# Graph preparation, first convolution and the recurrence of length one as one program of twenty slots

## The diff under test

`setup`, `l0_gnn` and `l0_lstm` become one function, `front`, with one program. It has 20 slots. Slot i does the first product of group i, the second of group i-1, the third of i-2, the fourth of i-3, and the length-one cell of group i-4; the preparation of the edges is cut into steps, one in each of the slots 4 to 14. Each convolution stage has one PSUM bank and one SBUF buffer instead of two. The weights come in eight pieces, each for two slots, and are rounded one slot's part at a time. The length-one cells all use the second half of the PSUM banks; the cells of the other lengths run after the slots, in the order of before. The square root of the degrees moves from ScalarE to GpSimd, and the logarithm of the edge weights to the start of the next program. `X` and `whole` are loaded after the slots, because the raw weights and the preparation's tiles lie in their place.

```diff
-                    setup(nc, m, xt, adj, gnn_w, lstm_w, vecs, bg0, bg1, src, dst)
-                    l0_gnn(nc, m, xt, late_w)
-                l0_lstm(nc, m, x, whole_w)
+                front(nc, m, at0, x, xt, adj, gnn_w, lstm_w, whole_w, late_w, vecs, bg0, bg1, src, dst)
...
-        for i in range(NG // 2):
-            for q in range(2):
-                self.add(1, i, 0, q, 2)
+        for i in range(NG):
+            self.add(1, i, 0, 1, 0)
...
+        xw, h, hw, xts = gates[:, 0, 0, :], gates[:, 0, 1, :], gates[:, 0, 2, :], fc
+        lraw = early("lraw", [128, LSTM_COLS])
+        late_raw = early("late_raw", [128, LATE_COLS])
...
+        CHUNK, LATE_CHUNK = LSTM_COLS // NG, LATE_COLS // NG
+        CHUNKS = (0, 1, 4, 5, 6, 7, 8, 9, 10, 11, 12, 13, 14, 15, 2, 3)
+        SETUP_BANK = 5
+        SLOTS = NG + 4
...
+            @block.gpsimd
+            def _(pool):
+                def cut_weights(i):
+                    w, l = chunk(i)
+                    pool.wait_ge(w_hi, i + 1)
+                    nc.gpsimd.tensor_tensor(m.lstm[:, LO, w], lraw[:, w], f32(m.lstm[:, HI, w]), ALU.subtract)
+                    nc.gpsimd.tensor_tensor(m.late[:, LO, l], late_raw[:, l], f32(m.late[:, HI, l]),
+                                            ALU.subtract).then_inc(w_lo, 1)
+                def cut_state(c):
+                    hi_, lo_ = in_H(c)
+                    pool.wait_ge(h_hi, c.no + 1)
+                    nc.gpsimd.tensor_tensor(lo_, cols(c, hf[:, c.q, 0:c.n]), f32(hi_), ALU.subtract).then_inc(H_done, 1)
...
+                for i in range(SLOTS):
+                    if live(i, 0):
+                        cut_weights(i)
...
+                    if live(i, 4):
+                        cut_state(order[i - 4])
...
+            @block.vector
...
+                def edges(i):
+                    if i == 4:
+                        v.wait_ge(edges_in, 4 * 16)
...
+                    if i == 5:
+                        for t in range(ET):
+                            chain(vec.tensor_scalar(perm[:, t, :], keyrow[:, :], keycol[:, t:t + 1], None, ALU.is_lt,
+                                                    ALU.add, accum_out=rank[:, t:t + 1]), wait=False)
+                        for k in range(2):
+                            for t in range(ET):
+                                chain(vec.tensor_scalar(bcast[:, k, t, :], ones[:, :], colf[:, k, t:t + 1], None, ALU.mult),
+                                      wait=k == 1 and t == ET - 1)
...
+                for i in range(SLOTS):
+                    if live(i, 3):
+                        g = i - 3
+                        v.wait_ge(H_hi, g + 1)
+                        take_lo(nc, H[:, LO, g, :], ps[:, 3, :], H[:, HI, g, :], relu=True).then_inc(H_lo, 1)
+                    if live(i, 0):
+                        cast_weights(i)
+                    if live(i, 4):
+                        c = order[i - 4]
+                        v.wait_ge(gate_act, c.gate0 + 2)
+                        vec.tensor_tensor(cell[:, c.q, :], gates[:, c.q, 0, :], gates[:, c.q, 2, :],
+                                          ALU.mult).then_inc(cell_done, 1)
+                    if live(i, 2):
+                        g = i - 2
+                        v.wait_ge(prod[2], g + 1)
...
+                        with_bias(hw, ps[:, 2, :], bg1b).then_inc(hw_ready, 1)
+                    if live(i, 4):
+                        state(order[i - 4])
+                    edges(i)
+                    if live(i, 0):
+                        v.wait_ge(prod[0], i + 1)
...
+                        with_bias(xw, ps[:, 0, :], bg0b).then_inc(xw_ready, 1)
...
+            @block.tensor
...
+                for i in range(SLOTS):
+                    if live(i, 3):
+                        g = i - 3
+                        pe.wait_ge(hw_ready, g + 1)
+                        wait(pe, H_lo, g)
+                        for b, w in enumerate(group4(hw)):
+                            last = nc.tensor.matmul(ps[:, 3, b::GB], w, adj_t, start=True, stop=True)
+                        last.then_inc(prod[3], 1)
+                    if live(i, 4):
...
+                        from_x(order[i - 4])
+                    if live(i, 2):
...
+                        mm_each(nc, ps[:, 2, :], h, w1).then_inc(prod[2], 1)
+                    if live(i, 1):
+                        g = i - 1
+                        pe.wait_ge(xw_ready, g + 1)
...
+                        mm_each(nc, ps[:, 1, :], xw, adj_t).then_inc(prod[1], 1)
+                    if live(i, 0):
...
+                        mm_each(nc, ps[:, 0, :], xts[:, i % 2, :], w0).then_inc(prod[0], 1)
+                    edges(i)
...
+            @block.sync
+            def _(sp):
+                def weights(u):
+                    a, n = CHUNKS[2 * u] * CHUNK, 2 * CHUNK
+                    sp.dma_start(lraw[:, a:a + n], lstm_w[:, a:a + n]).then_inc(w_in[u], 16)
+                    a, n = 2 * u * LATE_CHUNK, 2 * LATE_CHUNK
+                    sp.dma_start(late_raw[:, a:a + n], late_w[:, a:a + n]).then_inc(w_in[u], 16)
+                sp.dma_start(m.gnn[:, :], gnn_w).then_inc(gnn_in, 16)
+                sp.dma_start(xts[:, 0, :], xtd[:, 0, :]).then_inc(landed[0], 16)
+                sp.dma_start(bg0b[:, :], bg0.partition_broadcast(128)).then_inc(bias_in, 16)
+                sp.dma_start(bg1b[:, :], bg1.partition_broadcast(128)).then_inc(bias_in, 16)
+                sp.dma_start(xts[:, 1, :], xtd[:, 1, :]).then_inc(landed[1], 16)
+                sp.dma_start(m.vec[:, :], vecs).then_inc(vec_in, 16)
+                weights(0)
+                weights(1)
...
+                nc.scalar.activation(m.loga[:, :], m.loga[:, :], ACT.Ln, bias=m.eps_log[:, 0:1]).then_inc(logged, 1)
```

More of the change, by code:

```diff
@@ L521, in __init__ @@
         self.tanh_at = tanh_at
-        first = (2 * i + q) * size // GB
+        first = i if p == 1 else (2 * i + q) * size // GB
         self.groups = range(first, first + size // GB)
@@ L560, in __init__ @@
             for i in range(self.turns(p)):
-                self.add(p, i, 0, 0, 0 if held else 1)
+                self.add(p, i, 0, 0, 0)
                 if held:
@@ L585, in sb, with sem, early @@
             return ctx.enter_context(nc.sbuf_tensor(name, shape, dt))
+        def sem(name):
+            return ctx.enter_context(nc.semaphore(name))
+        place = [at0]
+        def early(name, shape, dt=F32):
+            t = nc.alloc_sbuf_tensor_at(name, shape, dt, offset=place[0])
+            place[0] += -(-4 * math.prod(shape[1:]) // 32) * 32
+            return t
         gates = sb("gates", [128, 2, 4, 512])
@@ new lines, in front @@
+        row_i = early("row_i", [128, E], I32)
+        col_i = early("col_i", [128, 2, ET], I32)
+        rowf = early("rowf", [128, E])
+        colf = early("colf", [128, 2, ET])
+        ones = early("ones", [128, 128])
+        node = early("node", [128, 1])
+        rank_no = early("rank_no", [128, E])
+        edge_no = early("edge_no", [128, ET])
+        keyrow = early("keyrow", [128, E])
+        keycol = early("keycol", [128, ET])
+        rank = early("rank", [128, ET])
+        sorted_row = early("sorted_row", [128, 2, E])
@@ new lines, in front @@
+        onehot = early("onehot", [128, 2, E])
+        dste = early("dste", [128, ET, 128])
+        edge_adj = early("edge_adj", [128, ET])
+        anorm = early("anorm", [128, 2, 128])
+        sums = early("sums", [128, 4])
+        dinv = early("dinv", [128, 1])
+        power = early("power", [128, 1])
+        half = early("half", [128, 128])
+        assert place[0] <= at0 + 4 * (B * D + WHOLE_COLS)
+        gnn_in, bias_in, vec_in, edges_in, x_landed = [sem(f"in_{n}") for n in ("gnn", "bias", "vec", "edges", "x")]
@@ new lines, in front @@
+        w_in = [sem(f"in_w{u}") for u in range(NG // 2)]
+        landed = [sem(f"in_xt{u}") for u in range(2)]
+        prod = [sem(f"a_prod{s}") for s in range(4)]
+        xw_ready, h_ready, hw_ready, H_hi, H_lo, w_hi, w_lo, lbias_made = [sem(f"a_{n}") for n in (
+            "xw", "h", "hw", "H_hi", "H_lo", "w_hi", "w_lo", "lbias")]
+        made, dv, pe_s, rooted, chained = sem("su_made"), sem("su_dv"), sem("su_pe"), sem("su_root"), sem("su_chain")
+        gate_prod, gate_act, parts, cell_done, tanh_done, h_raw, h_hi, h_done, H_done = [sem(f"b_{n}") for n in (
+            "gate_prod", "gate_act", "parts", "cell", "tanh", "h_raw", "h_hi", "h", "H")]
@@ L595, in l0_lstm @@
         ps = m.ps
-        gate_prod, gate_act, parts, cell_done, tanh_done, h_raw, h_hi, h_done, H_done = [
-            ctx.enter_context(nc.semaphore(f"b_{n}")) for n in (
-                "gate_prod", "gate_act", "parts", "cell", "tanh", "h_raw", "h_hi", "h", "H")]
         cells = Cells()
-        order = cells.order
+        order, by = cells.order, cells.by
+        later_cells = order[NG:]
         W = m.lstm[:, :, :].rearrange("a k (p w g c) -> a k p w g c", p=SKIPS, w=2, g=4)
```

(254 more changed lines are left out.)

388 lines of the change are left out of this document (49 added, 339 removed).

## What the kernel has to compute

```python
# x: [64, 128, 128] (batch, node, feature), adj: [128, 128]
def _L0_gnn_ref(x, adj, Wg0, bg0, Wg1, bg1, Wih, Whh, bih, bhh):
    h = relu(einsum('ts,bsh->bth', adj, x @ Wg0 + bg0))
    h = relu(einsum('ts,bsh->bth', adj, h @ Wg1 + bg1))
    for p in range(1, 5):                      # recurrences of length 1, 2, 3, 4
        nw = 128 // p
        wins = h[:, :nw * p, :].reshape(64 * nw, p, 128)
        last = _lstm_last(Wih[p - 1], Whh[p - 1], bih[p - 1], bhh[p - 1], wins)
        h = h.at[:, arange(nw) * p + (p - 1), :].set(last.reshape(64, nw, 128))
    return h
# L1 needs dinv = rsqrt(degrees of adj + eye); L2 needs log(adj[src, dst] + 1e-8)
# and, for each of the 256 edges, its source and destination nodes (src, dst)
x = layernorm(x + L0(x, adj)); x = layernorm(x + L1(x, adj))
x = layernorm(x + L2(x, src, dst, adj)); x = layernorm(x + L3(x, adj, adj))
```

## Where the time went without the edit

| quantity | value |
|---|---|
| median of three executions | 858.91 us |
| the profiled execution's own time | 859.65 us |
| its span in the trace | 857.9 us |
| busy: TensorE matmul (PE), weight load (PEld) | 765.2 us (89%), 644.0 us (75%) |
| busy: VectorE (DVE), ScalarE (ACT), GpSimd (POOL) | 545.6, 451.6, 210.4 us |
| TensorE clock granted, mean | 0.955 of full speed |
| moved by DMA | 17.54 MB, a mean of 20 GB/s |

### Profiler output for the unedited kernel

How to read it: one execution, slowest core, us unless ns; L and a number is a source line. 1 busy time by engine, 2 the same in 40 slices (tenths; PEclk the granted TensorE clock), 3 DMA queues, 4 the chain that set the end, 5 groups by cost and what they waited for, 6 DMA issues and landing times. The chain is left out here.

```text
span 857.9 us, 12485 instructions
## 1 busy us (share of the span) xinstructions
PE 765.2 (89%) x4589; PEld 644.0 (75%) x4589; DVE 545.6 (64%) x1371; ACT 451.6 (53%) x796; POOL 210.4 (25%) x341
## 2 busy tenths in 40 slices
PE   2999988999999999488596799899799999999995
PEld 1899766889998888355332677688688999999994
DVE  4466698777777676699676678598613434343433
ACT  1233786676777556255575576545544444434441
POOL 1033353221110010766101477233301010101011
PEclk9799999999999999699997899999989999999998
DMA  4321700000000000000000000000000000000001
GB/s 154 93 76 42 219 6 1 1 0 1 2 1 1 0 1 1 0 1 0 1 0 0 1 2 1 1 2 2 1 1 1 26 13 26 13 25 13 25 13 50
DMA packets 14909, 17.54 MB, mean 20 GB/s; under 512 B 1408, under 2 KB 10368, under 8 KB 14720
## 3 DMA queue, kind: packets, MB, share of 16 engines
q1 hardware_dynamic: 14848, 16.74, 6.5%
HBM read 12.54 MB, written 4.19 MB: 20 GB/s over the span
## 5 line engine op out<-in xcount | busy, mean ns | idle before, releaser
L686 ACT ACTIVATE gates<-ps,lbias 128x512 f32<-128x512 f32 (+1 forms) x252 | 145.9, 637 | 19.5 <-PE ps L112 13.7
L628 POOL TENSOR_TENSOR H<-hf,H 128x512 fp32r<-128x512 f32 (+1 forms) x36 | 55.3, 1535 | 205.3 <-DVE H L706 205.3
L110 PE MATMUL ps<-H,lstm 128*128 128x512 f32 (+1 forms) x252 | 94.9, 377 | 7.5 <-ACT gates L686 5.4
L112 PE MATMUL ps<-H,lstm 128*128 128x512 f32 (+1 forms) x252 | 93.9, 373 | 0.0
L111 PE MATMUL ps<-H,lstm 128*128 128x512 f32 (+1 forms) x252 | 93.5, 371 | 0.0
L1439 ACT ACTIVATE f_h<-ps 128x512 f32<-128x512 f32 x96 | 57.3, 597 | 67.6 <-PE ps L112 64.3
L699 DVE TENSOR_TENSOR hf<-gates,tanc 128x512 f32<-128x512 f32 (+1 forms) x72 | 59.9, 833 | 38.8 <-ACT tanc L675 31.1
L131 DVE TENSOR_TENSOR f_a<-ps,f_a 128x512 fp32r<-128x512 f32 x32 | 22.1, 692 | 88.3 <-ACT f_a L124 88.3
L675 ACT ACTIVATE tanc<-cell 128x512 f32<-128x512 f32 (+1 forms) x72 | 42.1, 585 | 59.1 <-DVE cell L732 55.8
L110 PEld LDWEIGHTS ps<-H,lstm 128*128 128x128 f32 x252 | 48.1, 191 | 19.3 <-ACT gates L686 7.0
L1402 PE MATMUL ps<-whole,f_h 128*128 128x128 f32 x512 | 59.9, 275 | 0.7 <-ACT f_h L1439 0.7
(11 more groups left out here) (224 smaller groups left out, 1848.3 us busy)
## 6 DMA issues: line engine op xcount, KB each, us to landing
xt<-in_xt SPq DMA_DIRECT2D x16, 256.0 KB, 2.7
out<-f_res SPq DMA_DIRECT2D x32, 128.0 KB, 1.9
lraw<-in_lstm_w SPq DMA_DIRECT2D x1, 2048.0 KB, 9.3
late_raw<-in_late_w SPq DMA_DIRECT2D x1, 768.0 KB, 4.2
whole<-in_whole_w SPq DMA_DIRECT2D x1, 576.0 KB, 4.1
gnn<-in_gnn_w SPq DMA_DIRECT2D x1, 192.0 KB, 2.3
row_i<-in_src SPq DMA_DIRECT2D x1, 128.0 KB, 4.1
row_i<-in_dst SPq DMA_DIRECT2D x1, 128.0 KB, 3.9
```

The costliest lines, as they stand in the source:

```text
L110: nc.tensor.matmul(out, wh, xh, start=start, stop=False)
L112: return nc.tensor.matmul(out, wl, xh, start=False, stop=stop)
L628: nc.gpsimd.tensor_tensor(lo_, cols(c, hf[:, c.q, 0:c.n]), f32(hi_), ALU.subtract).then_inc(H_done, 1)
L686: nc.scalar.activation(gates[:, c.q, g, 0:c.n], ps[:, 4 * c.q + g, 0:c.n], ACT.Tanh if g == 2 else ACT.Sigmoid, bias=m.lbias[:, col:col + ...
```

## On the chip

Faster: a run takes 3.1% less time than it did.

The kernel with the change took 832.43 us (median of four executions, 831.02 to 832.90), the kernel before 858.80 us (four executions, 857.20 to 859.82). The ratio is 0.9691, with a 95% interval of 0.9676 to 0.9705: 26.4 us less. The profiled execution took 831.02 us, with a span of 829.3 us.

A forecast was written before the change was run, and what follows sets the result against it. VectorE narrowly sets the slot at 6.5 us; filling until 21 us, twelve slots of some 78 us and 15.5 us of draining start length two near 114.5 instead of 132.5 us. The 18 us saved give 841 us, range 833 to 849.

The forecast's parts named there:

- The step that failed: In a full slot VectorE needs 6.3 us, 6.5 us with semaphores, and narrowly sets the slot; twelve take some 78 us.
- VectorE's waiting on GpSimd in the edge steps: In the slots the edge step follows the new state, so about 1.2 us is added to VectorE's time per slot.
- the first bias sum: On VectorE at the front's start: waits only for weights, inputs and biases, until 10 us instead of 25.66 us.
- the end of the filling: The four filling slots, partly at the low clock, end near 21 us.
- The draining slots: The four slots after the twelve full ones take 15.5 us.
- TensorE's first length-two product: After the draining slots, the length-two cells start near 114.5 us in the changed kernel.
- The point of comparison: Start of length two before the change: near 132.5 us, from 160 gate products by 136 us, 16 more than 144.
- TensorE's share of a slot: In a full slot: 3.6 us for four products, 2.3 us for nine gate products, some 0.3 us with edges; about 6 us.
- The later stages: After the front they stay as they are, but for a logarithm and its table load.
- The logarithm at the next program's start: With its table load, the only change expected in the later stages; no size given.
- The way to a slower kernel: In twelve full slots TensorE, waiting for VectorE through single buffers, falls to low clock: 12 us each, 907 us; slower 0.04.

## Afterwards

### Why the prediction was wrong in size

The direction held: it said faster, by 18 us, with 841 us and a range of 833 to 849 us. The measured 832.43 us lies 0.6 us under the range.

**The main cause of the outcome.** The gain comes from work that had a stage to itself and now runs in the idle time of other engines. The preparation had been a VectorE chain of 11.93 us in 23.5 us with TensorE busy for 5.80 us. The convolution filled TensorE (51.19 of 53 us), and the length-one cells filled VectorE (39.91 of 41 us). In the changed kernel one stretch of 73 us holds 72.87 us of TensorE and 68.02 us of VectorE. Taking the overlap away again shows it: with the preparation put back ahead of the slots the kernel lost 7.1 us, with the cells put behind them 11.7 us, and with both 20.9 us (by the ratios to the kernel before, which make the whole gain 26.6 us on that chip; by the profiled spans 10.5, 13.4 and 22.8 of 28.6 us), although that last kernel still was one program with no barriers between the stages and with weights in pieces. About 5.7 us remain for all that this kernel keeps. How these divide among the barriers, the loads and the rest was not tried.

The Trainium skill, Perfetto Trace Analysis, Optimization Strategy, says that a kernel whose most-contended engine changes over time may gain from interleaving those regimes. The trace agrees: with the stretches of different full engines interleaved, VectorE reached its first new state of length two at 111.3 us instead of 139.2 us.

**The step that failed.** A full slot is one in which all the kinds of work run, the four products of the convolution, a length-one cell and, in most, a step of the preparation. The prediction took VectorE to need 6.3 us in it, 6.5 us with semaphores, and so to set the slot above TensorE's "about 6 us". A slot took 6.05 us, and VectorE was busy for about 5.6 us of it (68.02 of 73 us). Twelve slots took 72.6 us instead of 78 us, which is 5.4 us of the miss. The term that was too large is VectorE's waiting on GpSimd in the edge steps (those of the preparation), taken as 1.2 us a slot. With the edge step moved ahead of the new state, away from GpSimd's subtraction, ten groups of its instructions took 4.62 us instead of 12.55 us: 7.9 us over eleven slots, 0.72 us each.

That move shortened the slots by only 0.09 us each, although it did not free VectorE of all its waiting: some 3.5 us of it came back in the cell's product and in a rounding of weights. TensorE sets most slots. One without an edge product takes 5.68 us there (56.12 to 61.80 us, by the starts of the fourth products), and with all edge steps taken out of the slots it takes 5.67 us, with VectorE busy for 51.45 of 68 us. Twelve of 5.68 us make 68.2 us. The edge steps' products add, by their starts in the changed kernel, 1.73 us (42.60 to 44.33 us), 0.44, 0.45 and 0.56 us, so TensorE accounts for about 71.3 of the 72.6 us. Most of the rest is VectorE's: slots 5, 6 and 7 took 6.01, 6.24 and 7.65 us, and 5.77, 5.68 and 7.41 us with the edge step moved, while the other nine agree within 0.04 us. So VectorE held TensorE back in three slots, by 1.0 us in all, and not in every slot.

**The start and the end of the slots.** The prediction put the first bias sum at 10 us and the end of the filling at 21 us. It began at 7.89 us, 0.4 us after the first piece of weights had landed, and slot 4 began at 18.65 us: 2.4 us better. The draining slots were taken as 15.5 us and took 15.0 us (91.23 to 106.23 us): 0.5 us better. With the slots that makes 8.3 us, so TensorE's first length-two product came at 106.23 us instead of 114.5 us.

**The point of comparison.** The prediction put that same product near 132.5 us before the change, counting sixteen products back from 136 us. It began at 128.69 us: by their starts only fourteen lie between, and TensorE waited 2.45 us for ScalarE among them (up to 134.07 us). By this product the cells start only 22.5 us earlier. But TensorE ran ahead: VectorE's first new state of length two came 10.5 us behind it before (139.18 us) and 5.0 us now (111.27 us), so that state comes 27.9 us earlier, and the next program 27.3 us. The prediction reckoned with neither the 3.8 us nor this difference of 5.4 us. That the two nearly cancel is luck. Why TensorE is less far ahead now was not tried.

**What held.** TensorE's share of a slot, 6 us, was right. The later stages stay nearly as they were: they begin 27.3 us earlier at the next program and end 28.6 us earlier in the profiled executions, which lie 28.6 us apart; the medians are 26.4 us apart. The last 1.5 us of this arise between the first and the last output tile (187.6 us before, 186.1 us now), and their cause stays open. The logarithm at the next program's start left no visible loss.

**The way to a slower kernel.** The prediction saw it in TensorE falling to the low clock through waits on VectorE, with 907 us. The granted clock was 1.00 from 19 to 92 us, and no wait of TensorE shows in its rows from 18 to 93 us. The starts of its products show what the modelled ends hide, some 1.0 us of waiting for VectorE in slots 5 to 7. The single buffers left it no longer idle than that. That it had other products of the slot to do while VectorE emptied one explains this, but was not tried by itself.

**The new state.** In the old order it took 1.80 us, beginning while GpSimd subtracted and ending after it. In the slots it takes 0.80 us in most: there GpSimd's subtraction for the cell before has ended by then (in slot 7 it had run from 38.06 to 39.39 us, and the new state began at 42.87 us). With the cells behind the slots it took 1577 ns on average again. The shorter new state is part of why the cells fit beside the other work.

### What to carry to other kernels

Where stages have different full engines and do not need each other's last result, sum each engine's work of one step over all stages: the largest sum is the length of a merged step, and here TensorE's 6 us was the answer. Waits between two engines that are not the limit should not be added to that sum, only to that engine's own, and if two sums lie as close as here (VectorE about 5.6 us, TensorE 5.9 us), neither should be called the limit before one has been relieved. A merged program costs a fill and a drain (18.65 and 15.0 us here), which count beside the steps. To compare the start of a stage before and after, take an event on the engine that lags: TensorE's first product moved by 22.5 us where the stage moved by 27.9 us.

### What the runs showed of the hardware

VectorE's instructions that began while GpSimd subtracted two SBUF tiles differed. A product of two SBUF tiles of 128x128 took 1.20 us instead of 0.28 us. A scaling of 128x4 elements took 1.27 us instead of 0.22 us, and a cast of 128x256 1.38 instead of 0.28 us. A row sum that began 0.03 us after GpSimd's start kept its 0.28 us. The Trainium skill, SBUF — State Buffer, Who interferes with whom, says that the pair of ports is locked for one whole instruction and that a tensor_reduce on trn2 never contends; the trace agrees, by these durations.

The granted clock in the windows read 1.00 from 7.5 to 19 us. Yet the products of four matmuls there (eight records) took 2.07 and 1.92 us at 8.63 and 10.49 us, and 1.06 us from 14.19 us on. In the kernel before, such a product took 1.91 us at 28.28 us, where the column read 0.50 (25 to 30 us). So a clock of 1.00 in that column does not prove the full pace at the start of a program; the duration of a known product does.
